# New turn orders for five instruction queues of a sixteen-graph kernel, and filling matmuls left out

### What does this kernel compute?

```python
x = x + gated_graph_gru(layernorm(x), adj)         # g0: 3 steps of messages and GRU
x = x + mixture_of_experts(layernorm(x))           # f0: 8 experts, 128 -> 256 -> 128
x = x + graph_attention(layernorm(x), adj)         # g1
x = x + slice_attention(layernorm(x))              # f1: 8 heads, 64 slices
x = x + mean_aggregation(layernorm(x), adj)        # g2
x = x + mamba2_block(layernorm(x))                 # f2: chunks of 128
x = x + two_layer_graph_mha(layernorm(x), adj)     # g3: 4 heads, masked softmax
x = x + routed_mlp(layernorm(x))                   # f3: top half of the nodes
```

### Which lines change?

All the strings of turns are new, on the queues of loads and stores, TensorE, ScalarE, VectorE and GpSimd, in all five segments. Each lane's own sequence of work is as before; what changes is how the lanes are interleaved on each engine. TensorE's strings have no digits any more, so none of the identity matmuls is issued. Nothing else differs. The diff, cut to the load queue, TensorE's first string, the ends of its second string and its inner (third) string, the inner string of ScalarE and those of GpSimd:

```diff
 SP_TURNS = (
-    ("eala"),
+    ("aela"),
     ("el"),
-    ("lael"),
-    ("lelal"),
+    ("leal"),
+    ("lllea"),
     ("l"),
 )
 PE_TURNS = (
-    ("7777777ppppp777777ap111ap1111aaaa111111aappa111111aa111111111111111111a666666a6666666aaaa666666aa7777777a77777"
-     "7aa777777777777777777a777777a7777777aaaa777777aa7777777a777777aa777777777777777777a777777777777777777777777777"
-    ("7777777ppppp777777ap111ap1111aaaa111111aappa111111aa111111111111111111a666666a6666666aaaa666666aa7777777a77777"
-     "7aa777777777777777777a777777a7777777aaaa777777aa7777777a777777aa777777777777777777a777777777777777777777777777"
-     "777eeee7777777e"),
...
-     "66llellleleellelleaa777eeeelllla77lleeeelleeeeeellll777777777777777777777777777777777777777lll"),
-    ("l777777lllla77llaeeee7777777aa77777laalllllllllalaeeallllelleeeleeeleeeeeeleeleelleeeaeeeeeaeelllleeleelleleee"
-     "eeleeeeeeeleealeeelalaalleeeealeealelaallaelllleaelealelelell666llellll66666lllleeaee77777leallealalllaleealel"
-     "llallelleeleeelallaellellelllleellelleaaeeelllleallleeeeleeeeeellll777777777777777777777777777777777777777lll"),
...
+    ("ppppppaaaaaapaapaaaapaaaaaaaaaaaaaaaaaaaaaaeeeee"),
...
+     "llealeeeeelallellllellleleellelleaaeeeellllaleleeelleeeeeelllllll"),
+    ("lalllllelaaleleaeallllelllallaaealllelleeeleeeleleeeeeeleeleeelleeaeeeeaeeelllleeelleleleeeeleeeeeeealeeleeela"
+     "laaleleeealeealealallaelllleaelelaelleellllelllllllleaeeeleallelaalllaleelaelllallelleeleeelallaellellelllleel"
+     "lelleaaeeeellllaleleeeleeleeeelllllll"),
...
 ACT_TURNS = (
...
-    ("llllalallllleeellllllllaeeeeeeeeeleeeaeeleealeeelllllallallleleelllleeaeeleeeeleeelellaallllllelelallleallllle"
-     "llelellleelellellalllellaeeleealllelelllll"),
...
+    ("lllalllalllleeeeellllllalleeeeeeeealeeeeleaeleeellllalllallleleelllleeaeeleeeeeleelellalllallleleallllalellell"
+     "lleellellelelelllallellleealeeallelellllll"),
...
 POOL_TURNS = (
     ("aeaeeee"),
-    ("eeeelealllllllellllllllllllleellllllelelleelllllllle"),
-    ("llalelllllllellllllllllllellelllelleleellllllllle"),
-    ("llelllllllelllllllllllllellllelellleeelll"),
-    ("llllllellllllllllllllllllllllllllllllllllllllll"),
+    ("eeeelaellllllllellllllllllllellllellleleelelllllllle"),
+    ("lallelllllllellllllllllllelllelelllleeellllllllle"),
+    ("llellllllllellllllllllllellelllellleleell"),
+    ("lllllllelllllllllllllllllllllllllllllllllllllll"),
 )
```

More of the change, by code:

```diff
@@ new lines @@
+    ("eeaeeeeeeaeeeeeeeaeeeeeeaeeeeeaeaeeeeeaeeeeeeaeeeaeeeeaeeeeeaeeeeaeeeaaaaaeeaeeaeeeeaaaeeeeeeaaeeaeaeaeeeeeaea"
+     "eaeeeaeeeeeeaaeeeeaeeeeeelllllllleeeeallealalellllallllaalaaallllelleelleeeeaeeelleeleleeeeeeaeeelellleeeleeel"
+     "eeleleeeeeleeeaeeeealeeeleealaaallleeeeleelealalleallllelealealelellellellllalllleaeeeleallaelallllaleellalell"
+     "llealeeeeelallellllellleleellelleaaeeeellllaleleeelleeeeeelllllll"),
+    ("lalllllelaaleleaeallllelllallaaealllelleeeleeeleleeeeeeleeleeelleeaeeeeaeeelllleeelleleleeeeleeeeeeealeeleeela"
+     "laaleleeealeealealallaelllleaelelaelleellllelllllllleaeeeleallelaalllaleelaelllallelleeleeelallaellellelllleel"
+     "lelleaaeeeellllaleleeeleeleeeelllllll"),
@@ L109 @@
+    ("llllleeeellelllellelleleellllleleeellllleeeeeeleeeleelleeeeeeeeeelleellelelelleeeeleeeeeeleeeleelllleeeeleelel"
+     "llellllelelelleellellelllllllleeeelelllellllelelellllleleleeleellllellelllleleelleleeeeellllleleeeleeleeeellll"
+     "lllllll"),
+    ("llllllllllllllllllllllllllllllllllllllllllllllllllllllllllllllllllllllllllllllllllllllllllllllllllllllllllllll"),
 )
 ACT_TURNS = (
-    ("aaaaapaaaaaaaaaaeeeeeeeeea"),
-    ("eeeaeeeeeeeaeeaeaeaeeeeaeeeeeeeeeeaeaaeaeaeeeeeeeeaeeeeeaaellllllllallealllleeeelllllllleaeeeeeeleaeeeleaeeele"
-     "aelllallllllelelellleaeleleeeeeeleelelllallallleleallllalllellellllleelleelelaelllllleleeleeaalllelelllll"),
@@ L114 @@
-    ("llllalallllleeellllllllaeeeeeeeeeleeeaeeleealeeelllllallallleleelllleeaeeleeeeleeelellaallllllelelallleallllle"
-     "llelellleelellellalllellaeeleealllelelllll"),
-    ("llllleeleelellleelllllllleeeeeeleeeeeleeleelllllllllleleellleleleeeeeleeelellellllllelelllllllelellellllelelee"
-     "lelllllllelleeeellleelllllllllllll"),
+    ("apaaaaaaaaaaaaaaeeeeeeeeea"),
+    ("eeeaeeeeeeeeaeeaaeeaeeaeeeeeeeeeeeaeaaeeaeaeeeeeeeeeaeeaaeellllllllaellalllleeellllllllaeeeeeaeleeeeeeleaeelee"
+     "aellllalllllleleellleleeaeleeeeleelellealllalllealaellllellllllellllleeleelelaelllllelleeleeaallleellllll"),
@@ L118 @@
+    ("lllalllalllleeeeellllllalleeeeeeeealeeeeleaeleeellllalllallleleelllleeaeeleeeeeleelellalllallleleallllalellell"
+     "lleellellelelelllallellleealeeallelellllll"),
+    ("lllleelleelllleeellllllelleeeeleeeeeeleeleelllllllllleleellleleeleeeeeleleellellllllelellllellllllelelllelelee"
+     "llelllllellleeeellelelllllllllllll"),
     ("llllllllllllllllllllllllllllllllllllllllllllllllllllllllllllllllllllllll"),
@@ L120 @@
 DVE_TURNS = (
[L121 to L130, removed]
+    ("aaaaaaaaaaaaaapppappaaaaapappppaappaaa"),
+    ("aeeeeeeeaeaeepeaeaeeeeeaeaeeapepeaeaeeaaeeeaeeeeaeaeeeeeaeaeeaeeeeeeaaaeeeeeeeeeeeeeeeeeeeeaeeeeeeaaeaeeeeaeaa"
+     "eaeeeeelllaleeaeaaelllllllllleallellleleealeaeleeallllelleleeelaaleelellllleleaaellealllleelellleleleelllellll"
+     "laeleeleeallealllllllelalaaleeeeeeelllllelleelllllleelleleelllllaeeleeeelleellllaleeeelllelleeeeeallelllaalaee"
+     "ele"),
+    ("lealallelaeeeeaelllllaleeeaaelellllllllalellllllellaeeeaeelellelleeeealalleelleelallllelaellellalleelellllelee"
+     "ellellllllaleelelleaealellllelllalleeeeeeaaelllllelleellllleelellelleelellelelaeelelellllleeeelllealealeeaeell"
+     "elllalaeeele"),
+    ("lellaleleeeeellllleleeeeeeelllllellllelllelllleleeeelelleellllelllleellllellellelllleelellleleleelllelllllleel"
+     "eeeelllllllllellleeeeeeellllellleellllelleleleelllleelleleleeleellllleleleelleleeeeellelllleeeelelllleleeeeell"
      "ll"),
```

### Where does the old version spend its time?

How to read it: one execution, slowest core, us unless ns; L and a number is a source line. 1 busy time by engine, 2 the same in 40 slices (tenths; PEclk the granted TensorE clock), 3 DMA queues, 4 the chain that set the end, 5 groups by cost and what they waited for, 6 DMA issues and landing times.

```text
span 3147.3 us, 59446 instructions
## 1 busy us (share of the span) xinstructions
PE 3047.3 (97%) x23003; PEld 2126.0 (68%) x23034; DVE 2202.2 (70%) x7047; ACT 1670.7 (53%) x3346; POOL 653.2 (21%) x788
## 2 busy tenths in 40 slices
PE   8999999999999999999999999999999999999999
PEld 5676676666667676666767666676666766667776
DVE  3466767767677776767777677776777777676654
ACT  1335546554665646456464655645465465545534
POOL 0011303113131221213122130312313031121312
PEclk9999999999999999999999999999999999999999
DMA  3000000000000000000000000000000000000000
GB/s 127 18 8 15 1 24 1 25 1 5 21 1 24 1 11 14 1 24 1 24 1 11 15 1 24 1 25 1 4 21 1 24 1 8 1 5 5 2 8 5
DMA packets 28761, 40.48 MB, mean 13 GB/s; under 512 B 1344, under 2 KB 17728, under 8 KB 28224
## 3 DMA queue, kind: packets, MB, share of 16 engines
q1 hardware_dynamic: 28480, 36.67, 3.6%
HBM read 28.28 MB, written 4.19 MB: 10 GB/s over the span
## 4 chain that ended last, share of the span: by engine, by line
PE 68%; DVE 16%; ACT 11%; issue 3%; POOL 2%; another core or an unknown queue 0%; DVEq 0%
PE ps L455 55%; ACT scratch L1096 8%; PE ps L933 6%; DVE scratch L1922 3%; DVE scratch L1424 3%; PE ps L1088 2%; DVE scratch L1418 2%; DVE xn L1421 2%; PE ps L462 2%; DVE stats L1436 1%; ACT L1096 1%; POOL rstd L2131 1%; PE ps L599 1%; ACT adjf L1096 1%; DVE x_in_ln L1421 1%
## 5 line engine op out<-in xcount | busy, mean ns | idle before, releaser
L1096 ACT ACTIVATE scratch<-scratch 128x512 f32<-128x512 f32 (+4 forms) x832 | 569.3, 691 | 132.7 <-DVE scratch L1922 108.2
L455 PE MATMUL ps<-scratch 128*128 128x128 f32 (+6 forms) x4608 | 533.7, 378 | 10.2 <-DVE scratch L1814 5.4
L455 PEld LDWEIGHTS ps<-weights_sb,scratch 128*128 128x128 f32 (+3 forms) x3840 | 451.9, 182 | 131.6 <-issue 104.3
L2153 POOL TENSOR_SCALAR scratch<-scratch 128x512 f32<-128x512 f32 x512 | 362.1, 723 | 759.3 <-DVE scratch L1929 758.6
L455 PE MATMUL ps<-weights_sb,scratch 128*128 128x128 f32 (+3 forms) x3840 | 492.5, 276 | 3.2 <-DVE scratch L1576 2.8
L1096 ACT ACTIVATE scratch<-ps,weights_sb 128x512 f32<-128x512 f32 x368 | 253.2, 688 | 410.0 <-PE ps L455 409.8
L455 PE MATMUL ps<-xT,weights_sb 128*128 128x512 f32 x864 | 439.6, 603 | 2.6 <-DVE scratch L1814 0.4
L455 PEld LDWEIGHTS ps<-scratch 128*128 128x128 f32 (+5 forms) x4608 | 333.9, 159 | 146.6 <-issue 71.0
L1922 DVE CUSTOM_DVE_ANT_0 scratch<-ps,nomask 128x512 f32<-128x512 f32 x512 | 333.3, 682 | 24.7 <-PE ps L455 24.7
L933 PEld LDWEIGHTS ps<-weights_sb,scratch 128*128 128x128 f32 x2048 | 226.1, 141 | 173.8 <-issue 126.5
L2131 POOL TENSOR_TENSOR rstd<-ve,minus_half 128x4 f32<-128x4 f32 x112 | 125.0, 1117 | 936.1 <-DVE ve L1421 936.1
(11 more groups left out here) (174 smaller groups left out, 4613.1 us busy)
## 6 DMA issues: line engine op xcount, KB each, us to landing
adj<-adj SPq DMA_DIRECT2D x16, 1024.0 KB, 5.4
weights_sb<-weights SPq DMA_DIRECT2D x1, 4605.0 KB, 21.7
x_in<-x SPq DMA_DIRECT2D x16, 256.0 KB, 3.1
scratch<-scratch SPq DMA_DIRECT2D x32, 128.0 KB, 2.3
out<-x SPq DMA_DIRECT2D x16, 256.0 KB, 2.3
scratch<-raw SPq DMA_DIRECT2D x1, 1645.0 KB, 11.3
weights_sb<-weights SPq DMA_DIRECT2D x1, 499.0 KB, 5.5
scratch<-raw SPq DMA_DIRECT2D x1, 384.0 KB, 4.3
```

The costliest lines, as they stand in the source:

```text
L455: return pe.matmul(o, lhsT, rhs, start=start, stop=stop, **k)
L1096: return act.activation(o, a, func, **k)
L2153: pool.tensor_scalar(p, p, cut(g, G3_RI + n, 1), 1.0, ALU.mult, ALU.mult).then_inc(s["att_p"], 1)
```

### How long did it take before?

| what | value |
|---|---|
| time, median of 3 runs | 3149.33 us (3148.76 to 3149.38) |
| span of the profiled execution | 3147.3 us |
| busy: TensorE, VectorE, ScalarE, GpSimd | 97%, 70%, 53%, 21% |
| the identity matmuls (line 1088), all | 4316, busy 279.3 us |
| the same between 0 and 200 us | 50.6 us |
| granted TensorE clock, mean | 1.000 |
| chain that ended last, shares | TensorE 68%, VectorE 16%, ScalarE 11%, issue 3% |

### What happened to the run time?

Run time went up by 1.6%.

The changed kernel takes 3200.24 us (median of 4 runs, 3199.78 to 3201.2) against 3149.36 us of the kernel before in the same comparison: 1.0161 times as long, 95% interval 1.0147 to 1.0176, or 51 us more.

The account below looks back on a forecast made before the run. The prediction took TensorE, busy 97% of the span, to bound the kernel. It summed 3149 + 26 (inner boundaries) + 14 (both ends) = 3189 us and predicted 3187 us, range 3135 to 3240.

Parts of the forecast that it names:

- That the fillers delayed nothing, so that leaving them out saves nothing: Graph boundary on TensorE: 78 fillers last 4.52 us, yet the next real matmul waits for a layernorm; removal gives almost nothing.
- That the new order doesn't close the hole at the boundary: Inner segment of TensorE: it still ends in seven late-lane turns in a row, so the hole stays open.
- That a hole of 4 to 5 us drops the clock, and the work behind it takes up to twice as long: Behind each hole on TensorE: clock from 2.4 to 1.2 GHz, matmuls of 1.10 and 2.84 us up to 3.9 us longer.
- 13 boundaries of 2 us, 26 us in all: Thirteen inner graph boundaries: half of up to 3.9 us counted, 2 us each, the rest hidden behind layernorm chains; 26 us.
- 14 us for both ends: First and last graphs: a tenth of at most 136 us of real work at half clock, 14 us for both.
- That the redrawn order counts as zero: Elsewhere in the kernel: the two orders differ by turns moved a few places, counted as zero, give or take 0.7%.
- The rival: Inner periods: clock stays 1.00, other lanes' matmuls fill the hole, saving 4.5 us of 13 periods; 0.17 for faster by over 0.2%.

### Why was the prediction right, and where it was off?

The main cause of the 51 us is TensorE's clock: with the identity matmuls (the fillers) gone, holes in its work let it fall from 2.4 to 1.2 GHz, and the real matmuls behind them run slowly. The old order of turns with the identity matmuls left out took 3199.83 us, ratio 1.0159, where the whole change, order and all, has 1.0161. The other way round, identity matmuls put into the new order at the graph boundaries, in one more hole of each inner period and in the last segment brought it back to 3159.63 us, ratio 1.0031.

- **That the fillers delayed nothing, so that leaving them out saves nothing: right.** At a boundary, 4.52 us of fillers and a wait of 0.48 us became one wait of 4.85 us for the same layernorm. With 66 of each period's 144 fillers left out of the old order, the time stayed at 3150.71 us, ratio 1.0004. (The period that the forecast calls about 188 us is 185.94 us from store to store; no term hangs on it.)
- **That the new order doesn't close the hole at the boundary: right**, by the same 4.85 us.
- **That a hole of 4 to 5 us drops the clock, and the work behind it takes up to twice as long: right.** The granted clock of three windows of 3 us at and behind the hole was 0.83, 0.50 and 0.53, and six matmuls that had taken 2.84 us took 4.80. TensorE's recorded mean clock over the span went from 1.000 to 0.961. The Trainium skill, page "TensorE: Matmul & The Clock Gate", section "What's actually happening", has the array at half rate by default until activity releases it; the 0.50 agrees.
- **13 boundaries of 2 us, 26 us in all: nearly right, with luck in the share that was counted.** The thirteen steady periods grew from 2417.5 to 2439.7 us, 22.2 us or 1.7 us each. The forecast took up to 3.9 us of delay behind each hole and counted half, as some hides behind other engines. In the changed kernel the matmuls behind one hole ran at the low level from 1545.49 to about 1551.4 us, which by estimate is 3 us of delay, and with the clock held up a period of the new order is 185.72 us, so 1.9 us of it reached the end. But the half was no more than a guess: the old order without fillers, with the same hole, lost 0.6 us a period.
- **14 us for both ends: the term that was mis-sized, by half.** From the start to the first store it cost 10.2 us, in the last but one stretch 5.6 and in the last 13.5: 29.3 us. The forecast took a tenth of the work of the last 197 us at half clock and let this stand for the start too, saying that the load phase has slack. In fact the mean clock of the last 152 us was 0.83, and with the fillers of the last segment back that stretch took 137.7 us again at 1.00. Nor did the start have slack where it counts: with its fillers left out and all else as before, the kernel took 3171.84 us, 21.7 us more, and in its trace nearly all of the delay arose behind the first 36 us. With 15 us more in this term and 4 us less in the other, the sum of 3189 us that the forecast made becomes the measured 3200.
- **That the redrawn order counts as zero: right in the total, by luck, as the sum of two effects that cancel.** Both orders without fillers take 3200 us. But the new one brings the first store 10.8 us earlier (417.0 against 427.8 us), and gives 14.6 us back in the steady periods (2439.7 against 2425.1 us); it gains 2.4 us more in the last two stretches. With the clock held up, its period is 185.72 us against 185.94.

The rival, that the clock stays up and the order fills the holes (3091 us), needed both conditions and had neither.

What stays open: why a low clock costs the new order 1.9 us in a period and the old one 0.6, each against its own period with the clock held up. The clock over the 30 us around a boundary was 0.89 in all thirteen periods of the new order, which took 187.3 to 187.75 us; it was 0.89 too in nine of the old order's, and these took from 185.93 to 186.74 us, while its other four, at 0.83, took 187.01 to 187.13. And the old order with its run of 78 fillers took 186.24, 185.95 and 185.93 us in the three periods where the clock fell to a mean of 0.94 over these 30 us, as long as the same periods of the kernel before (186.25, 185.94 and 185.93), while the new order lost 1.57 us at 0.94. So the length of the dip alone doesn't set its price; where the slow matmuls fall among the waits may, but no run isolated this.

### What carries over to other kernels?

Matmuls that compute nothing can be worth their place where TensorE would idle for several microseconds before work that sets the end: in the old order here 4316 of them saved 50 us, and the 858 that were left out by themselves turned out to have cost nothing measurable. Look for the longest wait in each period and at the sparse first and last stretches, and fill those; in this kernel's old order the short waits among dense work needed nothing. After redrawing an order, look for holes again: with the inner fillers at the boundary alone, the old order kept its period, while the new one had a second hole that cost 1.57 us in ten periods of thirteen. And judge a dip of the clock by what it does to the period, as three of them cost nothing here.

### What did the runs show of the hardware that was not expected?

A hole much shorter than the long one is enough at times. With 0.96 us of matmuls in a window of 3 us, 2.04 us of it a single wait, the clock fell in ten steady periods of one kernel and stayed at 1.00 in three, with the same instructions; the window of 5 us behind it stood at 0.66 to 0.73 in the ten and at 1.00 in the three. So a kernel can have two lengths for the same stretch of program within one execution, 185.72 and 187.29 us here.

Even shorter waits did it. In the old order with the run of 78 fillers at each boundary and the inner periods' other 66 left out, the clock fell behind three of thirteen boundaries, after waits of 0.48 and 0.69 us. Six matmuls there took 4.54 us in one period and 2.84 us in another, with the same waits ahead of them.

The recovery is not quick either: at the boundary of the changed kernel two windows of 3 us in which TensorE was busy for all of their 3.00 us still ran at 0.50 and 0.53.

The granted clock of a trace's first microseconds can be wrong. In the trace of the kernel before it stands at 1.00 throughout, yet four matmuls took 1.06 us at 24.69 us and four of the same kind took 0.60 us in the steady part. The durations of like matmuls tell the level there, where the record doesn't.
